# Where the layout of y is changed: the gating multiply of VectorE and the output projection of TensorE in a routed block with a gated scan

## The diff under test

The multiply writes y in the order in which its operands lie, by time, and no longer by tile. The projection then picks the 128 columns of tile `l` out of `kv` with a step of 16 elements (64 bytes) as its stationary operand; `by_time` is a view that the kernel had already.

```diff
@@ project (TensorE), line 882
                 for i in range(4):
                     for j in range(4):
-                        ins = pe.matmul(ps[4 + i][:, j * D:(j + 1) * D], kv[:, (4 * i + j) * P:(4 * i + j + 1) * P], WO[:],
+                        ins = pe.matmul(ps[4 + i][:, j * D:(j + 1) * D], by_time(kv[:])[:, 4 * i + j, :], WO[:],
                                         start=True, stop=True)
                     ins.then_inc(wo_ps, 1)
@@ scan (VectorE), line 1131
                 dve.wait_ge(proj_dve, 8 * (n + 1))
-                dve.tensor_tensor(kv[:].rearrange("p (l c) -> p c l", l=T), XT[:].rearrange("p (c l) -> p c l", l=T),
-                                  qg[:].rearrange("p (c l) -> p c l", l=T), mult).then_inc(y_ready, 1)
+                dve.tensor_tensor(kv[:], XT[:], qg[:], mult).then_inc(y_ready, 1)
```

## The computation

```python
def attn(x, gamma, wq, wk, wv, wa, wg, wo):          # x: (32, 256, 128) f32
    xn = x * rsqrt(sum(x * x) + EPS) * gamma * 128 ** 0.5
    q, k, v, g = xn @ wq, xn @ wk, xn @ wv, xn @ wg
    a = complex(*split(xn @ wa, 2))                  # gate: sigmoid(|a|) at angle(a)
    a = sigmoid(abs(a)) * exp(1j * angle(a))
    y = associative_scan(lambda i, j: (j.a * i.a, j.a * i.kv + j.kv), (a, k * v))   # along the 256 steps
    y = q * real(y) * silu(g)
    return y @ wo

x = x + 0.5 * ffn(layernorm(x))     # 16 experts, the best 2 of each row
x = x + attn(layernorm(x))
x = x + 0.5 * ffn(layernorm(x))
```

## Baseline

| | us |
|---|---|
| median of three runs | 867.21 |
| lowest, highest | 859.37, 871.79 |
| the profiled execution | 871.79 |
| its span | 870.1 |
| PE busy | 695.0 (80%) |
| PEld busy | 576.3 (66%) |
| POOL busy | 612.7 (70%) |
| DVE busy | 540.1 (62%) |
| ACT busy | 512.9 (59%) |
| granted TensorE clock, mean | 0.867 of full |

### Its profile

The page is one execution under the profiler, slowest core; times in us unless marked ns, Lnnn a source line. Parts: engine busy times, 40 slices in busy tenths (PEclk is TensorE's granted clock), DMA queues, the critical chain, the costliest instruction groups (busy, mean ns, idle before and its releaser), DMA issues.

```text
span 870.1 us, 15790 instructions
## 1 busy us (share of the span) xinstructions
PE 695.0 (80%) x4409; PEld 576.3 (66%) x4410; DVE 540.1 (62%) x1281; ACT 512.9 (59%) x1064; POOL 612.7 (70%) x551
## 2 busy tenths in 40 slices
PE   4667999998876998786878769896689779989880
PEld 4253988886366973486843769734669669879770
DVE  5897200318779996699964799875989648010311
ACT  1211567667778657777577676576676336646450
POOL 3377560677788887888877657778687778776575
PEclk9655799999968998888989689986798889999995
DMA  9897699894147661366733167541386657979882
GB/s 330 297 374 235 176 271 262 247 285 137 43 128 219 202 188 48 113 177 179 225 112 96 54 192 211 179 120 39 110 258 195 205 154 211 275 225 274 282 264 90
DMA packets 189278, 167.13 MB, mean 192 GB/s; under 512 B 19024, under 2 KB 176528, under 8 KB 188304
## 3 DMA queue, kind: packets, MB, share of 16 engines
q1 hardware_dynamic: 121168, 106.83, 40.6%
q0 software_dynamic: 16384, 33.72, 12.7%
q10 hardware_dynamic: 51648, 25.63, 10.0%
HBM read 104.57 MB, written 61.51 MB: 191 GB/s over the span
## 4 chain that ended last, share of the span: by engine, by line
PE 49%; ACT 15%; DVE 12%; DMA 11%; issue 5%; POOL 4%; SPq 2%; ACTq 0%; POOLq 0%; DVEq 0%
PE bank L793 16%; PE bank L810 14%; PE bank L870 8%; DMA WUP<-up_weights 7%; PE bank L719 4%; PE bank L783 4%; ACT eo L546 2%; PE bank L709 2%; DMA rows_out<-eo 2%; POOL rows_in L472 2%; DVE stats L922 1%; PE bank L882 1%; POOL rows_in L480 1%; ACT XT L588 1%; ACT kv L508 1%
## 5 line engine op out<-in xcount | busy, mean ns | idle before, releaser
L493 POOL DMA_INDIRECT got<-rows_out,IDX x256 | 290.9, 1136 | 119.8 <-issue 71.5
L793 PE MATMUL bank<-xsT,WUP 128*128 128x128 f32 x1564 | 230.0, 294 | 47.0 <-ACT xsT L557 34.1
L793 PEld LDWEIGHTS bank<-xsT,WUP 128*128 128x128 f32 x1564 | 208.5, 207 | 56.1 <-issue 39.5
L472 POOL DMA_INDIRECT rows_in<-XL,IDX x128 | 167.1, 1305 | 83.8 <-issue 33.9
L810 PE MATMUL bank<-W,hidT 128*128 x1564 | 214.8, 281 | 3.9 <-issue 1.6
L810 PEld LDWEIGHTS bank<-W,hidT 128*128 128x128 f32 x1564 | 193.8, 195 | 10.6 <-issue 7.1
L480 POOL DMA_INDIRECT rows_in<-XL,IDX x128 | 141.4, 1105 | 44.3 <-issue 27.8
L538 ACT ACTIVATE hidT<-bank 128x512 f32<-128x512 f32 x200 | 117.5, 588 | 86.6 <-PE bank L793 86.3
L546 ACT ACTIVATE eo<-bank,xs 128x128 f32<-128x128 f32 x391 | 122.2, 363 | 70.3 <-PE bank L810 64.4
L870 PE MATMUL bank<-XT,WA 128*128 128x512 f32 x192 | 93.4, 646 | 17.1 <-DVE qg L1087 9.7
L557 ACT ACTIVATE xsT<-bank 128x256 f32<-128x256 f32 x200 | 73.5, 373 | 41.6 <-PE bank L783 40.1
(11 more groups left out here) (144 smaller groups left out, 843.3 us busy)
## 6 DMA issues: line engine op xcount, KB each, us to landing
WUP<-up_weights SPq DMA_DIRECT2D x400, 128.0 KB
xs<-rows_in SPq DMA_DIRECT2D x100, 258.0 KB, 4.5
rows_out<-eo ACTq DMA_DIRECT2D x91, 256.0 KB
rows_in<-kv SPq DMA_DIRECT2D x16, 774.0 KB, 12.1
rows_in<-XL,IDX POOLq DMA_INDIRECT x256, 3.5
got<-rows_out,IDX POOLq DMA_INDIRECT x256
out<-X SPq DMA_DIRECT2D x4, 1024.0 KB, 5.9
X<-in_L_attn_x SPq DMA_DIRECT2D x3, 1024.0 KB, 11.8
```

Of the source, the lines that this page charges most:

```text
L472: pool.indirect_dma_start(rows_in[slot], bass.IndirectOffsetOnAxis(IDX[:, g, j, 0:1], 0), XL[:, b, j, :], None).then_inc(first_put[i], 16)
L493: pool.indirect_dma_start(got[:, k, j, :], None, rows_out[SLOT[f, g, half]][0:rows, :], bass.IndirectOffsetOnAxis(IDX[:, g, j, k:k + 1], 0 ...
L793: ins = pe.matmul(ps[2 + u % 2][:, k * P:(k + 1) * P], WUP[:, u, a, c * P:(c + 1) * P], xsT[:, u % 2, a * P:(a + 1) * P], start=True, stop ...
```

## Measured

The kernel now needs 0.75% more time.

The kernel became slower by 0.75%: 872.93 us against 867.76 us (medians of 20 runs each), a ratio of 1.0075 with a 95% interval of 1.0053 to 1.0095, or about 6.5 us (0.0075 x 868), between 4.6 and 8.2. These two medians lie 5.2 us apart; the ratio goes by more runs than they do (44 of the changed kernel), and both stand inside the interval. In a second comparison, on another occasion, it stood at 1.0073 (1.0045 to 1.0100). The profiled execution has a span of 878.2 us, where the one of before had 870.1.

The account below looks back on a forecast made before the run. The prediction took TensorE to bound the kernel where the change acts. It added 3.7 us for three strided projections and took off 1 us for the shorter multiply, +2.7 us on 867.2: 870 us, range 861 to 884.

Parts of the forecast that it names:

- within 2%: Whole kernel: the time stays within 2% of before; chance 0.83, against 0.04 for faster and 0.13 for slower.
- 3.7 us for three longer projections: TensorE's three projections in the chain: the strided weight load adds 1.25 us to each, 3.7 us in all.
- 1 us for a shorter multiply: VectorE's multiply: 1.49 us less, four times, nearly none on the path; indirect gain counted as 1 us.
- the price from VectorE's strided writes: Projection's weight load: strided writes made VectorE's pass 1.65 times as long, so 0.65 of the load is added, 39 ns.
- the 60 ns: Projection on TensorE: about half of a record's 120 ns should be the weight load, some 60 ns.
- TensorE bounds the stage: Where the change acts, TensorE sets the time; the strided load's cost there is on the path.
- the projection does not wait for y: Projection began at 309.56, behind ScalarE's emptying of expert results, 3.6 us after y was there.
- VectorE's 6 us: The multiply's saving of 1.49 us, four times, 6.0 us of VectorE; nearly none of it on the path.
- The credit of 1 us: GpSimd's indirect DMA issue that began inside the multiply should end about 1.5 us earlier; 1 us counted for all.
- counted out of the chain: Output projections: only three were counted in the chain, at 1.25 us more each; the fourth added nothing.

Follow-up runs that it names:

- other rows: Kernel before with the 16 column blocks of y picked in another order, so y is added to other rows; 1.0004 (0.9981 to 1.0028).
- multiply with filler: Kernel before with the contiguous multiply alone and, ahead of it, a 1300-column multiply whose result is unused; 0.9992 (0.9965 to 1.0020).

## Afterwards

### Why the time rose by 6.5 us, and which steps of the prediction held

The change took a 64-byte step out of a multiply's writes on VectorE and put it into the weight loads of TensorE's output projection. 870 us was forecast from 867.2, +2.7 us, as "within 2%"; measured was 872.93 us against 867.76, +6.5 us (4.6 to 8.2). The time was inside the range of 861 to 884, but that is in part luck. The prediction added 3.7 us for three longer projections and took off 1 us for a shorter multiply. The first term measured 10.2 us (three times 3.41), the second did not show, and two things were not seen: slack behind the second projection, and what the fourth one does. With the measured price the same sum would have been +9.2 us, outside the measured 4.6 to 8.2.

**The main cause is the strided weight load.** A record of the projection (a weight load and its matmul) took 227 ns in place of 120, and a projection of 32 records 7.25 us in place of 3.84. With this part alone the kernel was 0.61% slower (0.31 to 0.92%); with the whole change in the first three of the four groups alone, 0.86% (0.49 to 1.24%), as much as with all of it. The step of the prediction that failed in size is the one that took the price from VectorE's strided writes, 1.65 times as long on half of the record's 120 ns, 1.25 us a projection: it was 3.41 us. The factor itself was close, as the load went from 192 to 312 ns, 1.63 times; which no run explains and which may be chance; wrong was the 60 ns that it was put on, with no row behind them. A run with steps of 8, 12, 16 and 32 bytes, each in one projection of the kernel, had projections of 4.04, 5.85, 7.74 and 7.88 us. So the price goes by whether neighbouring columns share 16 bytes, and at 12 bytes, where half of them do, half of it was paid. The Trainium skill has it so, in Advanced Engine Details and Errata, section Memory Cachelines, and the traces agree with that rule: 8 bytes are nearly free, 16 and more cost the whole.

**That TensorE bounds the stage held in groups 1 and 3.** From the start of a projection to the first attention matmul of the next group the traces have, before and after:

| group | before us | after us | more us |
|---|---|---|---|
| 1 | 19.59 | 22.96 | 3.37 |
| 2 | 21.50 | 23.22 | 1.72 |
| 3 | 19.64 | 23.07 | 3.43 |
| 4 (to the next routing matmul) | 20.97 | 17.86 | -3.11 |

Groups 1 and 3 pass the 3.41 us on whole. That holds in other kernels too: over three executions each, with the old code and with the changed one, group 1 lies at 19.55 to 19.68 and 22.96 to 22.97 us, group 3 at 19.64 to 19.90 and 23.06 to 23.09, and group 2 at 21.19 to 22.17 and 23.12 to 23.22, so that its part is 1.0 to 2.0 us.

The rows add up to +5.4 us, within the measured 4.6 to 8.2, but that proves little, since the stretches between them differ from one execution to the next as well. With the change in the first three groups alone the last row reads 15.27 us, as the rows came sooner there, and the same sum is +2.7 us, where the repeated runs measured about +7.5.

**In group 2 VectorE was the last.** The prediction said that the projection does not wait for y, which held, and took VectorE's 6 us for slack because of it. But VectorE also adds the product to X behind the projection, and TensorE waits for these adds before it reuses their banks. Before, in that group (timeline: start, length):

```profile
429.04 3.18 DVE L922 BATCH_NORM_STATS2 stats<-X 128x6 f32<-128x128 f32 x16
432.25 2.48 DVE L1138 TENSOR_TENSOR X<-bank,X 128x512 f32<-128x512 f32 x4
435.00 1.15 PE L810 MATMUL bank<-W,hidT 128*128 x8 [1.33 <-ACT hidT L538]
```

The projection was done at 430.53, yet the adds ended at 434.73 and the next matmul went off 0.27 us later; the profile names ScalarE, which had been done for 0.8 us. In all five kernels with the short projection there this matmul of group 2 follows the last add by 0.26 or 0.27 us. After, VectorE waits at the adds instead, and the matmul comes 2.2 us behind the last of them:

```profile
441.03 0.69 DVE L1137 TENSOR_TENSOR X<-bank,X 128x512 f32<-128x512 f32 x1 [0.63 <-PE bank L882]
...
443.96 1.06 PE L810 MATMUL bank<-W,hidT 128*128 x8
```

There the longer projection first used up VectorE's lateness. The two halves of the change therefore do not add up: with the contiguous multiply alone the kernel was 0.53% faster (0.27 to 0.79%), with as much time of VectorE put back by an unused multiply 0.08% (-0.20 to 0.35%); beside the slow projection the same unused multiply made nothing slower (1.0022, 0.9990 to 1.0055, against 1.0073 to 1.0075 without it). The credit of 1 us by way of GpSimd's earlier issues of indirect DMA failed: the gain went with VectorE's time although the issues stayed short.

**The fourth projection is free, and more than free where rows are late.** It was counted out of the chain, rightly; what was missed is that it can pay. Before, TensorE stood idle behind it for 3.5 us until rows arrived, and the granted clock of the next 7 us was 0.54 (1.2 GHz nearly throughout). With the longer projection there was no wait and the clock behind it was 1.00 (2.4 GHz); it did fall for about 3.5 us, but inside the projection, which took no longer for it. With the change in the fourth group alone the kernel was 0.31% faster (0.05 to 0.57%). By the traces the gain needs the late rows. With the change in the first three groups alone TensorE waited only 0.6 us behind the short fourth projection, the clock stayed at 1.00, and the stretch of the table took 15.27 us, less than any kernel took with the long one (17.85 to 18.68). Whether the fourth group gains or loses within the whole change is therefore open: 0.75% and 0.73% slower with it, 0.86% without, intervals that overlap.

What stays open: the 4.6 us that the multiply alone gained are not located in its trace. TensorE's next matmul after the adds of group 2 went off 7.84 us behind the start of the projection, where it was 8.31 us in the kernel before; but it was 8.09 and 9.06 us in two other kernels with the old multiply there, and 7.56 us with the unused multiply, which was not faster. Why the run with the unused multiply beside the slow projection lay below the change is not explained; their intervals overlap. Nor is it shown why the clock falls inside the longer fourth projection.

### What to carry to other kernels

A layout can be paid for by the writer or by the reader. Here the strided write cost VectorE 1.49 us per 2048 columns and the strided weight load cost TensorE 3.41 us for the same data, so leave the step on the engine with slack, and keep the columns of a stationary operand side by side, or at most 8 bytes apart for float32 (12 bytes cost 2.0 us, 16 the whole). To see whether an engine has slack, look not only at who waits for the changed operation but at the next operation where the two engines meet, here the adds behind the projection. When one stage gets longer, look for waits behind it that it fills, and compare the granted clock there: idle time taken away can give back more than its own length. Where the wait itself can be avoided, as with the rows on time here, the shorter stage is still the better one (15.27 against 17.85 us).

### What the runs showed of the hardware that was not expected

The strided projection keeps its pace when the clock falls. In the fourth group of the changed kernel (TensorE alone: length, busy, granted clock, DMA share, GB/s):

```profile
694.50:695.00 0.50, 0.50 (x4) 1.00 0.68 198
...
696.00:698.00 2.00, 2.00 (x11) 0.70 0.63 146
698.00:700.00 2.00, 2.00 (x11) 0.50 0.92 261
```

Two microseconds at a granted clock of 0.50 hold as many matmuls as two at 0.70, and the projection took 7.21 us at a mean of 0.76 where it took 7.25 at 1.00 in the third group. In all five kernels with a step of 64 bytes in the fourth projection its mean clock was 0.76 and its length 7.20 or 7.21 us. The stretch of low clock fell into work whose pace does not follow the clock.

In the kernels with a contiguous projection in the fourth group a long wait behind it comes with a low granted clock in the 7 us from the next matmul: 3.5 us and 0.54 (before), 3.0 us and 0.55 (contiguous multiply alone), 3.2 us and 0.60 (other rows), 3.6 us and 0.76 (multiply with filler). The longest wait has the highest clock of these four, so the wait's length alone does not set it. Where only the first three groups were changed the rows came 0.6 us after the projection, and the clock was 1.00.

A GpSimd issue of an indirect DMA that begins inside a long VectorE instruction ends behind it: 3.40 us for one that began inside the multiply of 3.78 us in the kernel before, 1.25 us inside one of 1.51 us and 1.89 us inside one of 2.29 us; undisturbed ones took about 1 us. In the kernel before, 46 issues between 280 and 790 us began inside a single VectorE operation of 2.2 to 3.8 us, and all 46 ended behind it. The Trainium skill, SBUF — State Buffer, section SBUF: two separate sides, says that VectorE, in an operation of a mode that uses both of its ports, keeps GpSimd from writing the descriptors of such a DMA; these rows show the same for a float32 multiply of two operands in SBUF.
